# Reordering the first rounds, the change of phases and the feed-forward rounds of a two-layer kernel on eight cores

**Profile.** One profiled execution on the slowest core, in us unless ns is written; L12 is line 12 of the kernel. 1 busy time (PEld: TensorE's weight loads), 2 busy tenths in 40 slices (PEclk: granted clock), 3 DMA queues, 4 the chain that ended last, 5 costly groups with the idle time before them and its releaser, 6 DMA issues.

```text
span 772.2 us, 12148 instructions; the slowest of 8 cores (762.2 to 772.2 us)
## 1 busy us (share of the span) xinstructions
PE 722.9 (94%) x3766; PEld 326.8 (42%) x3766; DVE 609.4 (79%) x825; ACT 584.9 (76%) x710; POOL 217.3 (28%) x370
## 2 busy tenths in 40 slices
PE   5997799999999999999989998999879999999993
PEld 2453344444444444445334544444324444444441
DVE  5598987989999998999999395869496877864415
ACT  4459689798898988889878869595987969672523
POOL 4113010020220603011115084173423535351203
PEclk9999899999999999999989999999999999999997
DMA  8991927544273444628929838066756554140202
GB/s 200 218 213 27 191 82 166 190 109 110 109 157 128 106 139 126 165 83 166 155 89 218 257 126 272 2 164 218 203 167 168 172 181 148 56 136 28 98 12 110
DMA packets 73456, 109.36 MB, mean 142 GB/s; under 512 B 49584, under 2 KB 49584, under 8 KB 73392
## 3 DMA queue, kind: packets, MB, share of 16 engines
q1 hardware_dynamic: 69936, 96.00, 41.7%
q0 software_dynamic: 3456, 12.58, 10.4%
HBM read 76.06 MB, written 33.55 MB: 142 GB/s over the span
## 4 chain that ended last, share of the span: by engine, by line
PE 54%; DVE 16%; issue 12%; POOL 7%; ACT 5%; DMA 3%; SPq 1%; DVEq 1%; POOLq 0%; ACTq 0%
PE PS L654 28%; PE PS L605 23%; DVE gb L1265 3%; PE PS L644 3%; ACT junk L787 2%; POOL tmp L434 2%; DVE dq L1236 2%; POOL rs L423 2%; DMA ln1F<-ln 1%; DVE r L1222 1%; DVE bnst L1180 1%; DMA xin<-x 1%; POOL nb L438 1%; PE PS L618 1%; DVE ub L1228 1%
## 5 line engine op out<-in xcount | busy, mean ns | idle before, releaser
L605 PE MATMUL PS<-xc,w_a 128*128 128x512 bf16 x960 | 212.7, 382 | 6.1 <-DVE xc L1321 4.9
L605 PEld LDWEIGHTS PS<-xc,w_a 128*128 128x128 bf16 x960 | 94.5, 99 | 122.0 <-issue 10.6
L654 PE MATMUL PS<-w_c,hb 128*128 128x512 bf16 x512 | 113.3, 380 | 1.9 <-ACT hb L868 1.9
L605 PE MATMUL PS<-xc,w_b 128*128 128x512 bf16 x512 | 112.1, 379 | 3.1 <-ACT r L821 3.1
L1228 DVE TENSOR_TENSOR_SCAN ub<-r,ub,c 128x512 f32<-128x512 bf16 x64 | 82.2, 1285 | 7.2 <-DVE r L1222 1.2
L434 POOL TENSOR_SCALAR tmp<-mv 128x2 f32<-128x2 f32 (+1 forms) x30 | 17.5, 583 | 228.8 <-DVE mv L1183 226.9
L654 PEld LDWEIGHTS PS<-w_c,hb 128*128 128x128 bf16 x512 | 49.1, 98 | 65.3 <-issue 8.2
L605 PEld LDWEIGHTS PS<-xc,w_b 128*128 128x128 bf16 x512 | 49.9, 98 | 63.5 <-issue 4.2
L1265 DVE TENSOR_TENSOR_SCAN gb<-gb,hcar,tb 128x512 f32<-128x512 f32 x64 | 76.7, 1261 | 0.0
L654 PE MATMUL PS<-fvd,dq 128*128 128x512 bf16 x256 | 68.3, 391 | 3.9 <-DVE dq L1347 3.9
L1356 DVE SCALAR_TENSOR_TENSOR ob<-PS,w_c 128x1024 f32<-128x1024 f32 x27 | 32.6, 1222 | 45.0 <-PE PS L654 45.0
(11 more groups left out here) (153 smaller groups left out, 1173.6 us busy)
## 6 DMA issues: line engine op xcount, KB each, us to landing
y<-ob SPq DMA_DIRECT2D x59, 512.0 KB, 3.0
xin<-x SPq DMA_DIRECT2D x34, 512.0 KB, 6.1
xs<-x SPq DMA_DIRECT2D x18, 512.0 KB, 6.5
qt<-y SPq DMA_DIRECT2D x8, 512.0 KB, 9.6
xin<-y SPq DMA_DIRECT2D x8, 512.0 KB, 5.6
ub<-y SPq DMA_DIRECT2D x8, 512.0 KB, 5.6
gb<-y SPq DMA_DIRECT2D x8, 512.0 KB, 5.4
w_a<-wr POOLq DMA_DIRECT2D x4, 512.0 KB, 12.3
```

The lines of the kernel that those rows point to most:

```text
L605: mm = pe.matmul(bank(b), w[:, (m * KC + k) * 128:(m * KC + k + 1) * 128], act[:, k, :], start=(k == 0), stop=(k == KC - 1))
L654: mm = pe.matmul(bank(b + half), act[:, k, s * 128:(s + 1) * 128], rhs(k, half * 512), start=(k == 0), stop=(k == KC - 1))
```

**Old kernel.**

| what | value |
|---|---|
| time, median of 3 runs | 775.77 us (773.92 to 778.06) |
| the profiled execution: its own time | 773.8 us |
| its span on the slowest core, and on the others | 772.2 us; 762.2 to 769.3 us |
| mean granted clock of TensorE, slowest core | 0.977 |
| busy: TensorE (PE), VectorE (DVE), ScalarE (ACT), GpSimd (POOL) | 722.9, 609.4, 584.9, 217.3 us |
| PE busy in 0 to 40 us, and in 720 to 772 us | 30.76 and 39.56 us |
| PE busy in 40 to 80, 80 to 120, 360 to 400 us | 35.56, 35.58, 35.10 us |
| PE busy in 480 to 520, 520 to 560, 560 to 600 us | 37.44, 37.28, 34.42 us |
| DVE busy in 320 to 360 and 360 to 400 us | 36.88 and 38.23 us |
| the scan of `scan_r` (L1228), x64 | 82.2 us busy, 1285 ns each |
| the scan of `scan_h` (L1265), x64 | 76.7 us busy, 1261 ns each |

**Reference program.**

```python
def _layernorm(x, axis=-1, eps=1e-5):
    m = jnp.mean(x, axis=axis, keepdims=True)
    v = jnp.var(x, axis=axis, keepdims=True)
    return (x - m) / jnp.sqrt(v + eps)

# layer A: x [8, 4096, 1024]
x_conv = _causal_depthwise_conv(x, conv_weight, conv_bias)        # 4 taps
r_t = sigmoid(x_conv @ Wr_w.T + Wr_b)
i_t = sigmoid(x_conv @ Wi_w.T + Wi_b)
a_t = jnp.power(sigmoid(log_a), 8.0 * r_t)
b_t = jnp.sqrt(jnp.clip(1.0 - a_t * a_t, 1e-06, None)) * (i_t * x_conv)
log_A = jnp.clip(jnp.cumsum(jnp.log(jnp.clip(a_t, 1e-07)), axis=1), -80.0, None)
A = jnp.exp(log_A)
h = A * jnp.cumsum(b_t * jnp.exp(-log_A), axis=1)
attn = _rmsnorm(h @ out_w.T, norm_w)                              # eps 1e-6

# layer F
xr = mu_r * x + (1.0 - mu_r) * x_prev                             # x_prev: one token earlier
xk = mu_k * x + (1.0 - mu_k) * x_prev
ffn = sigmoid(xr @ W_r.T) * (jnp.square(relu(xk @ W_k.T)) @ W_v.T)

# the sandwich
x = x + _layernorm(attn(_layernorm(x)))
x = x + _layernorm(ffn(_layernorm(x)))
```

**Patch.** In phase one, the statistics and the first three norms of chunk 2 move into round 0, and GpSimd copies the halo of chunk 2 ahead of its last reciprocal roots. In round 1 ScalarE takes the roots after four sigmoids, VectorE clips four blocks of r ahead of the products with h, and the evictions of the output are set elsewhere. The projection of two subtiles takes h by halves of the features (`out_by_halves`), in all rounds from 1 to 6 and for the last chunk. Chunk 0 of phase two gets its `mul_q`, `add_x2` and squares one round earlier, and two squares move from VectorE (the removed `square_x2`) to ScalarE; `mul_q` of chunk 1 moves from the change of phases into round 6. At the change of phases `mix_k(0)` goes ahead of the last four `scan_r`, and the mix for r is made by halves (`mix_r0`). The buffers of half of fv and of the norms of phase two are swapped: fv goes to `ln1`, the norms of chunks 1 to 7 to `tb`. In phase two `square_k` goes ahead of other work of VectorE from round 3 on, and the calls of ScalarE in rounds 1 to 7 are reordered.

```diff
--- before.py
+++ after.py
@@ -57,7 +57,7 @@

 def on_act(c, s):

-    return s < 2 if c == 0 else c >= 2 and s % 2 == 1
+    return s < 2 if c == 0 else c >= 2 and s % 2 == 1 and (c, s) != (2, 1)

...
@@ -149,13 +149,14 @@

             return xs[:, s % 2, :] if s < 2 or c == 0 else X[(c + 1) % 4][:, s, :]

-        n3 = ln1
         fF = ln1F
         xk, ka = xc, dq
         xr_of = (r16, hb)
         d0 = bass.AP(fvd, 0, [[4 * D, 128], [CH, KC], [1, CH]])
         wcf = bass.AP(w_c, 0, [[KC * D, 128], [1, KC * D]]).bitcast(F32)
-        fvb = bass.AP(tb, 0, [[KC * CH, 128], [1, KC * CH]])
+
+        n3t = bass.AP(tb, 0, [[KC * CH, 128], [D, SUB], [1, D]])
+        fvb = bass.AP(ln1, 0, [[SUB * D, 128], [1, SUB * D]])
...
@@ -544,7 +544,10 @@
             ln1_rstd(1, 1)
             four(w_c, "ow", "w_ow")
             for c in range(NCH):
-                if c >= 1 and c + 1 < NCH:
+                if c == 1:
+                    halo(2)
+                    ln1_rstd(2, 1)
+                elif 2 <= c < LAST:
                     ln1_rstd(c + 1, 1)
                     halo(c + 1)
                 if c == LAST:
...
@@ -561,14 +564,13 @@
                 if c == LAST:
                     on.wait_ge("pi", 8 * NCH)
                     four(w_b, "fr", "w_fr")
+                    on.wait_ge("pt", TURNED.index((3, 0, SUB - 1)) + 1)
+                    weight(fvb[:, 0:2 * D], "fv", "w_fvb", 4 * D, 6 * D)
+                    weight(fvb[:, 2 * D:4 * D], "fv", "w_fvb", 6 * D, 8 * D)
                     q_scale(1)
                     on.wait_ge("xrm", 8)
-                    on.wait_ge("lX3", 32)
                     weight(fvd[:, 0:2 * D], "fv", "w_fva", 0, 2 * D)
                     weight(fvd[:, 2 * D:4 * D], "fv", "w_fva", 2 * D, 4 * D)
-                    on.wait_ge("hs", 8 * NCH)
-                    weight(fvb[:, 0:2 * D], "fv", "w_fvb", 4 * D, 6 * D)
-                    weight(fvb[:, 2 * D:4 * D], "fv", "w_fvb", 6 * D, 8 * D)
...
@@ -656,6 +658,20 @@
                     if half == 0 and first:
                         mm.then_inc(S[first], 1)
                 mm.then_inc(S[sem], 1)
+
+            def out_by_halves(c, banks_free):
+
+                for half in range(2):
+                    on.wait_ge("hb", 2 * c + half + 1)
+                    for s in range(2):
+                        if half == 0:
+                            banks_free(s)
+                        for n in range(2):
+                            for k in range(4 * half, 4 * half + 4):
+                                mm = pe.matmul(bank(out_bank(c, s) + n), hb[:, k, s * 128:(s + 1) * 128],
+                                               ow(k, n * 512), start=(k == 0), stop=(k == KC - 1))
+                        if half == 1:
+                            mm.then_inc(S["po"], 1)

             def ow(k, lo):
                 return w_c[:, k * D + lo:k * D + lo + 512]
@@ -712,11 +728,7 @@
                         on.wait_ge("sgi", 8 * c + 2 * q + 2)
                         conv(c + 1, q)
                     on.wait_ge("w_ow", 64)
-                    on.wait_ge("hb", 2 * c)
-                    on.wait_ge("sgi", 8 * c + 6)
-                    token_pair(hb, ow, "po", 0, out_bank(c - 1, 0))
-                    on.wait_ge("sgi", 8 * c + 8)
-                    token_pair(hb, ow, "po", 1, out_bank(c - 1, 1))
+                    out_by_halves(c - 1, lambda s: on.wait_ge("sgi", 8 * c + 6 + 2 * s))
                     for q in range(2, 4):
                         on.wait_ge("xc", n_xc(c + 1, 2 * (q - 2) + 1))
...
@@ -745,8 +757,8 @@
                     on.wait_ge("rl", SUB * c + s + 1)
                     token_pair(xr_of[c % 2], fr, "pf", s, f_bank(c, s))
                 if c == 0:
-                    on.wait_ge("hb", 2 * NCH)
-                    for s in range(SUB):
+                    out_by_halves(LAST, lambda s: on.wait_ge("sgf", s + 1))
+                    for s in range(2, SUB):
                         on.wait_ge("sgf", s + 1)
                         token_pair(hb, ow, "po", s, out_bank(LAST, s))
...
@@ -898,7 +910,9 @@
                 on.wait_ge("rs3", c + 1)
                 on.wait_ge("x2", i + 1)
                 on.turned(3, c - 1, s)
-                a.activation(n3[:, s, :], X[c % 4][:, s, :], AF.Identity, bias=nb3[:, i:i + 1],
+                if c == 1:
+                    on.wait_ge("hs", 8 * NCH)
+                a.activation(n3(c, s), X[c % 4][:, s, :], AF.Identity, bias=nb3[:, i:i + 1],
                              scale=rs3[:, i:i + 1]).then_inc(S["n3"], 1)
...
@@ -907,7 +921,7 @@
                 if c >= 1:
                     on.wait_ge("pv", SUB * c)
                 else:
-                    on.wait_ge("eg", 2 * NCH)
+                    on.wait_ge("eg", 2 * LAST + h // 2 + 1)
...
@@ -950,85 +964,98 @@
                 evict_xc(0, m)

             for c in range(NCH):
-                if c >= 1:
+                if c >= 2:
                     sqrt(c - 1, 0)
                     sqrt(c - 1, 1)
                 for m in range(KC):
                     sig_r(c, m)
-                    if m == 4 and c == 1:
-                        norm1(2, 1)
+                    if m == 3 and c == 1:
+                        sqrt(0, 0)
+                        sqrt(0, 1)
+                    if m == 3 and c == 2:
+                        norm1(3, 1)
                     if m == 4 and 1 <= c < LAST:
                         norm1(c + 1, 3)
-                    if m == 3 and c in (3, 4):
-                        square_o(0, 2 * (c - 3))
...
                 for m in range(KC):
                     sig_i(c, m)
                     if c == LAST and m == 0:
                         for s in range(SUB):
                             turned_out(3, 0, s)
-                    if c >= 1 and m == 0:
+                    if (c == 1 and m == 2) or (c >= 2 and m == 0):
                         cast_h(c - 1, 0)
-                    if c >= 1 and m == 2:
+                    if (c == 1 and m == 6) or (c >= 2 and m == 2):
                         cast_h(c - 1, 1)
                     if c == 0 and m == 1:
                         turned_out(1, 1, 0)
                         turned_out(1, 1, 2)
-                    if m == 6 and c == LAST:
-                        square_o(1, 0)
-                        square_o(1, 1)
+                if c in (2, LAST - 1):
+                    square_o(c // 6, 0)
+                    square_o(c // 6, 1)
                 if c < LAST:
                     for m in range(4):
                         evict_xc(c + 1, m)
-                    exp_s(c, 0)
+                    if c == 1:
+                        evict_o(0, 0)
                     if c >= 1:
+                        exp_s(c, 0)
+                    if c >= 2:
                         evict_o(c - 1, 0)
+                    if c >= 1:
                         evict_o(c - 1, 1)
                     for m in range(4, KC):
                         evict_xc(c + 1, m)
+                    if c == 0:
+                        exp_s(c, 0)
+                    if c == LAST - 1:
+                        square_o(1, 2)
+                        square_o(1, 3)
+                    if c == 1:
+                        evict_o(0, 2)
+                        evict_o(0, 3)
                     exp_s(c, 1)
-                    if c >= 1:
+                    if c >= 2:
                         evict_o(c - 1, 2)
                     exp_g(c, 0)
                     exp_g(c, 1)
-                    if c >= 1:
+                    if c >= 2:
                         evict_o(c - 1, 3)
-                    if 1 <= c < LAST - 1:
+                    if 2 <= c < LAST - 1:
                         norm1(c + 2, 1)
...
             evict_o(LAST - 1, 0)
-            square_o(1, 2)
-            square_o(1, 3)
+            square_q(1, 0)
+            square_q(1, 1)
             exp_s(LAST, 0)
             evict_o(LAST - 1, 1)
             exp_g(LAST, 0)
             evict_o(LAST - 1, 2)
             evict_o(LAST - 1, 3)
+            square_q(1, 2)
+            square_q(1, 3)
+            relu(0, 0)
             exp_s(LAST, 1)
             exp_g(LAST, 1)
             sqrt(LAST, 0)
             sqrt(LAST, 1)
-            relu(0, 0)
-            square_q(1, 0)
-            square_q(1, 1)
             relu(0, 1)
-            square_q(1, 2)
-            square_q(1, 3)
             relu(0, 2)
             relu(0, 3)
             sig_f(0, 0)
             sig_f(0, 1)
             cast_h(LAST, 0)
             sig_f(0, 2)
+            cast_h(LAST, 1)
+            sig_f(0, 3)
             square_o(2, 0)
             square_o(2, 1)
-            cast_h(LAST, 1)
-            sig_f(0, 3)
...
+            square_o(4, 0)
+            square_o(4, 1)
             norm4(1, 0)
             norm4(1, 1)
-            square_o(4, 0)
-            square_o(4, 1)
             sig_f(2, 0)
-            norm4(1, 2)
             square_o(4, 2)
             square_o(4, 3)
-            sig_f(2, 1)
```

(288 more changed lines are left out.)

44 lines of the change are left out of this document (7 added, 37 removed).

**Estimate beforehand.** TensorE was taken to bound the kernel, busy 722.9 of 772.2 us. Gains of 6.4 + 2 + 9.3 + 8.9, or 27 us, less 11 us given back, left 16 us: 760 us, within 751 to 771.

**Outcome.** New time over old: 0.9833, so faster.

The changed kernel takes 762.73 us (median of four executions) where the kernel before took 775.6 us beside it: ratio 0.9833, 95% interval 0.9806 to 0.9859, 13 us less. One of the four took 871.97 us, with a granted clock of 0.83 on the whole of die 0 (the kernel before had executions of this kind too), and the ratios here leave such executions out; the other three lie at 761.51 to 762.90 us. Run again later on chip 8, beside other experiments, it took 757.11 us against 772.55 us: ratio 0.9791, interval 0.9763 to 0.9819, 15.4 us less.

What follows compares the result with a forecast made beforehand.

Steps and rivals of the forecast that it cites:

- 11 us given back: Whole kernel: of 27 us gained, 11 us return through VectorE's load before the change of phases and new 1 to 3 us stalls.
- term of 8.4 us for the first rounds: Rounds 0 to 2: earlier transposes of chunk 2 remove 4.4 us and about 2 us low clock; halved other stalls, 2 us.
- Change of phases: Before the first k matmuls: delayed scans remove 4.9 us and 2.5 us of clock, halves of h 1.9 us; 9.3 us.
- feared late mix for r: Change of phases: mix for r stands behind the delayed scans, though TensorE wants it 5 to 7 us earlier than before.
- Feed-forward rounds: Phase two: 3.9 us wait for square of k, some 2 us clock, about 3 us of other 480 to 600 us stalls go.
- list of the four largest stalls: TensorE outside start and tail: 4.9 us before k, 4.4 us transposed chunk 2, 3.9 us square of k, 1.9 us h.

**Why the prediction was right: the size held, two of its terms didn't.**

The forecast was 760 us within 751 to 771, against 775.77 before: some 27 us of stalls and low clock taken away, 11 us given back. The kernel takes 762.73 us, 13 us less than the kernel before beside it, and 757.11 us in a second measurement, on chip 8, 15.4 us less. The time was met in part by luck: a term of 8.4 us for the first rounds left nothing that can be told from noise, and the stages with the largest losses were not named. Where stages are compared below, the times are medians of the eight cores in the second measurement. Taken in turn:

**The main cause is the removed stall ahead of the first k matmuls, with the waits of the feed-forward rounds second.** Four scans of VectorE stood ahead of the mix that the first k matmuls read, and TensorE waited 4.9 us; the change moves them behind it. With the four scans alone put back, the wait was 4.9 us again, a granted clock of 0.50 stood behind it, and the kernel took 762.3 us against 757.1 us on the same chip: 5.2 us from one reordering. With the feed-forward rounds alone ordered as before it took 5.5 us more by ratio (0.9862 against 0.9791), of which 2.2 us stood ahead of the rounds undone: 3.5 us of TensorE's schedule are theirs. With the first rounds alone as before it took some 2.5 us more, within the intervals. The last two runs were made on another chip, chip 5, with the changed kernel itself there only with zero weights; against that one they took 4.5 and 1.5 us more. Together the three parts are 11 to 13 of 15.4 us; the rest, halves of h and of the mix among it, wasn't isolated.

**Change of phases: right.** The step said that the wait of 4.9 us for the mix, 2.5 us of low clock behind it and the 1.9 us wait for h go, 9.3 us. They went. TensorE is nearly level with the kernel before at the r matmuls of chunk 3 (1.0 us behind) and 8.2 us ahead at the k matmuls of the second feed-forward round: 9.2 us, though the rounds in between can hold 1 or 2 us of it. The feared late mix for r costs a wait of 0.7 us on the slowest core.

**First rounds: wrong as a lasting gain.** The step said that starting the transposes of chunk 2 earlier is worth 6.4 us, and that half of the other stalls bring 2 us. TensorE does reach the r matmuls of chunk 2 some 7 us earlier (104.6 instead of 111.5), and a round later it is where it was (157.8 instead of 156.8). In its place a stall for the transposes of chunk 3 stands before the conv of round 2, which had none: 4.3 us on the slowest core in the first profile, 5.7 us in the second. The step that failed took a wait's disappearance from one round for a gain at the end. VectorE and the chain behind it set the pace there: the last statistics of chunk 3 end at 116.6 us before and at 117.6 us after, and TensorE, which came earlier, had to wait for what follows them, roots, halo and transposes. GpSimd's calls in that chain had become slower as well: the first takes 1.07 us instead of 0.19, beside VectorE's products and scans, where VectorE was idle for 3.46 us before, and the first transpose is issued 4.3 us later (123.5 instead of 119.2 us). How much of the new stall is due to that, no run isolates. With the statistics and a norm of chunk 3 moved up as well, the stall went on seven of the eight cores (0.6 us is left on the other), 1.6 us were gained, and waits for ScalarE appeared in its place, of 2.9 us on every core and of up to 3.3 us. So no single late instruction is the limit, though part of it can be had by order.

**Feed-forward rounds: the gain was under-sized, and its return wasn't placed.** The step said that the wait of 3.9 us for the square of k, 2 us of low clock and 3 us of the other stalls from 480 to 600 us go, 8.9 us. From the k matmuls of chunk 1 to those of chunk 4 TensorE needs 128.5 us instead of 138.6, 10.1 us less. But from chunk 4 to chunk 7 it needs 131.4 us instead of 124.3, 7.1 us more: waits of 0.4 to 2.0 us for evictions and relu, in rounds that had none. With these rounds alone in their old order TensorE has no wait there either, loses 10.6 us up to chunk 4 and gets 7.1 of them back by chunk 7.

**What is given back: more than forecast, and elsewhere.** The forecast gave back 11 us for VectorE's load at the change of phases and for new stalls in several rounds. At the change of phases next to nothing came back; 7.9 us did in round 2 and 7.1 us in feed-forward rounds 4 to 6, 15 us of 26 gained, by medians, which leaves 11 us where the forecast left 16. That the time falls by 13 and 15 us and not by 11 goes with the slowest core's place: the eight cores lay 10 us apart at the end of their matmuls before and 6 us after. The forecast didn't foresee this. Its list of the four largest stalls was also not right: waits of 2.5 us for ScalarE in 480 to 600 us and of 2.4 us in the first rounds were longer than the 1.9 us for h. It changes no term, as both lay in the stalls it counted by stretch.

**The clock: not foreseen, and not settled.** In the first measurement die 0 was granted 0.81 in stretches of some 15 us, of which some began with TensorE busy and not stalled, 20 us of TensorE's time on the slowest core by an estimate; the time was 762.7 us, and 757.1 us in the second measurement, where no core had such a stretch. The kernels before beside them differ by 3 us (775.6 and 772.6), so some 2.5 us of the time can be put down to the low stretches, or, as the two ratios' intervals overlap, less. In the first profile itself die 0 is 5.0 us longer than die 1 by medians (758.9 and 753.9 us), where it was 1.1 us shorter in the kernel before; that can be put down to them too. That they don't cost their 20 us goes with fewer waits: from 30 to 740 us TensorE waits 6.8 to 10.9 us on the cores of die 0 and 14.0 to 16.2 us on those of die 1, at 0.99. That real operands bring the stretches on was not shown: they were gone with zero weights, but also with real ones in every later profile. The Trainium skill, page "TensorE: Matmul & The Clock Gate", section "Seeing it yourself", says that a limiter takes a whole die to 13/16 of the clock once three of its cores run dense matmuls, and that operands of zeros don't trip it. The level and the die-wide fall agree with the first profile here (0.81 on all four cores of die 0); that dense matmuls on all cores bring it on doesn't agree with the later profiles with real operands, which had a mean clock of 0.983 to 0.994 on every core, and the measurement decides.

**What to carry to other kernels.**

Read a removed stall at the start of the next two rounds, not where it stood: if the engine or chain behind it is as late as before, the wait only changes its round, and it is the start of the later stages that tells the gain. A stall at a seam, where one engine runs work ahead of the one operand that all wait for, and where later work has slack, is the one to take; here four scans moved by a few instructions were worth 5 us of time. A wait removed from one engine can also slow another that runs beside it, as GpSimd's calls did here. And forecast the gain gross and the return by round: VectorE's or ScalarE's order that feeds TensorE earlier in one round can be paid for in the rounds behind it, as 15 of 26 us were here.

**What the runs showed of the hardware.**

- A granted clock of 0.81 for some 15 us at a time on all cores of one die, with TensorE busy ahead of it and no stall, in the first profile of the changed kernel and in none of the later ones. What brings it on stays open.
- GpSimd's calls on two elements per partition took 0.19 us while VectorE was idle (kernel before, 116.80 us) and 1.07 us beside VectorE's bf16 products (changed kernel, 118.49 us). With the statistics of chunk 3 moved up, they took 0.19 us beside VectorE's batch norm statistics at 110.79 us and 1.01 us beside its tensor_scalar at 113.76 us.
- Zero weights change neither the time nor the clock of the kernel before (ratio 0.9996, interval 0.9979 to 1.0013).
